# Reordering the prologue of an adaLN transformer block and moving two LayerNorm batches into its first large product

### What does this kernel compute?

```python
# x (8, 256, 512) f32; weights of the attention part are NF4 codes with scales per 64, plus rank-16 LoRA
mod = (silu(c) @ wmod).reshape(8, 6, 1, 512)          # sa, ca, ga, sb, cb, gb; ga, gb pushed away from 0
h  = layernorm(x) * (1 + ca) + sa
# attention part, no softmax: everything is linear in h
attn = (lin(h, Wq) + lin(h, Wk) + lin(h, Wv)) / 3
x1 = h + lin(attn, Wo)
d  = lin(silu(lin(x1, Wg)) * lin(x1, Wu), Wd)         # 14 tiles of 128 hidden columns
x  = x + ga * (x1 + d)
h  = layernorm(x) * (1 + cb) + sb
x  = x + gb * ffn(h)                                  # dense f16 weights
# lin(x, W, A, B) = x @ dequant(W).T + (x @ A.T) @ B.T
```

### What does the change do?

Loads: the first unit's codes come in two halves, with the first square in two halves as well; the LoRA block is loaded ahead of the scales, the first modulation weights ahead of the second unit's codes, the MLP's first codes ahead of its scales. VectorE copies the second pair of modulation columns ahead of the third unit's linear step. The last product of the fourth unit comes in four pieces, and each of the three sums on TensorE waits for its own piece. Batch 2 is modulated after the last fold and batch 3 behind the first x1 tile (with its transposes in PSUM banks 4 and 5, between x1 tiles); the moments of batches 4 and 5 and VectorE's first MLP linear step and product come after M1's low halves. Batches 5 and 7 are modulated by VectorE (`ln_modulate`, new there), and ScalarE only copies their high half (`ln_high`).

```diff
--- before.py
+++ after.py
@@ -158,6 +158,8 @@
         fold_bank = bank[0:4]
 
         def ln_bank(L):
+            if isinstance(L, int) and L == 3:
+                return bank[4:6]
             if isinstance(L, int) and 4 <= L < NB:
                 return bank[2:4]
             return bank[6:8]
@@ -170,6 +172,7 @@
             sem, ["scq_in", "mod_done", "row_done", "modT_ready", "clamp_step", "gates_out"])
         wmod_in = [sem(f"wmod_in{n}") for n in range(6)]
         codesA_in = [sem("codesA_in0"), sem("codesA_in1")]
+        codes_half, tail_used = sem("codes_half"), sem("tail_used")
         sco_in = [sem("sco_in0"), sem("sco_in1")]
         codes_in = [sem("codes_in0"), sem("codes_in1")]
         scales_in = [sem("scales_in0"), sem("scales_in1")]
@@ -251,12 +254,13 @@
                                  .rearrange("p a n -> p (a n)")).then_inc(sco_in[int(first > 0)], 16)
 
             sp.dma_start(csT.rearrange("p k b -> p (k b)"), cond).then_inc(cond_in, 16)
-            load_codes_a(0)
+            sp.dma_start(codesA[:, 0, 0:NU // 2], codes_a[0, :, 0:NU // 2]).then_inc(codes_half, 16)
+            sp.dma_start(codesA[:, 0, NU // 2:NU], codes_a[0, :, NU // 2:NU]).then_inc(codesA_in[0], 16)
             sp.dma_start(sc_q.rearrange("p t s -> p (t s)"), scales_qkv).then_inc(scq_in, 16)
+            sp.dma_start(lora_raw, lora).then_inc(lora_in, 16)
             load_scales_o(0, 1)
-            sp.dma_start(lora_raw, lora).then_inc(lora_in, 16)
+            load_wmod(0)
             load_codes_a(1)
-            load_wmod(0)
             load_scales_o(1, 4)
 
             sp.wait_ge(lora_split, 2)
@@ -288,10 +292,10 @@
             load_codes_a(3)
             load_x(4)
             load_x(5)
+            load_codes(0)
             sp.wait_ge(mod_done, 6)
             load_scales(0)
             load_scales(1)
-            load_codes(0)
             load_x(6)
             load_x(7)
             load_codes(1)
@@ -437,6 +441,14 @@
                 act.activation(dst, dst if again else codes, ACT.Square, bias=bias, scale=scale).then_inc(sq_ready, 1)
 
             def square_a(u, i):
+                if (u, i) == (0, 0):
+                    f, scale, bias, _ = SQUARES[0]
+                    act.wait_ge(codes_half, 16)
+                    act.activation(sq_a(f, 0)[:, 0:NU // 2], codesA[:, 0, 0:NU // 2], ACT.Square, bias=bias, scale=scale)
+                    act.wait_ge(codesA_in[0], 16)
+                    act.activation(sq_a(f, 0)[:, NU // 2:NU], codesA[:, 0, NU // 2:NU], ACT.Square, bias=bias,
+                                   scale=scale).then_inc(sq_ready, 1)
+                    return
                 if i == 0:
                     act.wait_ge(codesA_in[u % 2], 16 * (u // 2 + 1))
                 square(u, i, sq_a(SQUARES[i][0], u), codesA[:, u % 2])
@@ -468,6 +480,9 @@
                                           scale=modT[:, bass.ds(b, 1), kind + 4 + k],
                                           bias=modT[:, bass.ds(b, 1), kind + k])
                 last.then_inc(ln_mod, 1)
+                ln_high(L, b, dst, hmod)
+
+            def ln_high(L, b, dst, hmod):
                 act.wait_ge(ln_mod, L + 1)
                 view4 = dst[:, bass.ds(2 * b, 2)].rearrange("p j a k n -> p a k j n")
                 act.activation(view4[:, 0], hmod.rearrange("p k (j n) -> p k j n", j=2), ACT.Copy).then_inc(ln_hi, 1)
@@ -497,8 +512,8 @@
                     if i == 5 and u == 2:
                         act.wait_ge(lora_out, 64)
                         ln_modulate(0, 0, 0, hT, hmod1)
-                if u > 1:
-                    ln_modulate(u - 1, u - 1, 0, hT, hmod1)
+                    if i == 2 and u == 3:
+                        ln_modulate(1, 1, 0, hT, hmod1)
             for i in range(3):
                 square_m(0, 0, i, codesZ)
             attn_high(3)
@@ -507,7 +522,7 @@
             for ht in range(KT):
                 act.wait_ge(fold_done, ht + 1)
                 act.activation(M1T[:, ht, 0], fold_bank[ht], ACT.Copy, scale=MS / (3.0 * WS * WS)).then_inc(m_hi, 1)
-            ln_modulate(3, 3, 0, hT, hmod1)
+            ln_modulate(2, 2, 0, hT, hmod1)
 
             def x1_high(tg, k):
                 i = 4 * tg + k
@@ -516,14 +531,15 @@
                                ACT.Copy, scale=1.0 / MS).then_inc(x1_hi, 1)
 
             x1_high(0, 0)
+            ln_modulate(3, 3, 0, hT, hmod1)
+            x1_high(0, 1)
             square_m(0, 0, 5, codesZ)
-            x1_high(0, 1)
             ln_modulate(4, 4, 0, hT, hmod1)
             x1_high(0, 2)
             x1_high(0, 3)
             square_m(0, 0, 6, codesZ)
             x1_high(1, 0)
-            ln_modulate(5, 5, 0, hT, hmod1)
+            ln_high(5, 5, hT, hmod1)
             x1_high(1, 1)
             square_m(0, 0, 7, codesZ)
             x1_high(1, 2)
@@ -532,7 +548,7 @@
             ln_modulate(6, 6, 0, hT, hmod1)
             x1_high(2, 0)
             x1_high(2, 1)
-            ln_modulate(7, 7, 0, hT, hmod1)
+            ln_high(7, 7, hT, hmod1)
             x1_high(2, 2)
             square_m(1, 1, 0, codesZ)
             x1_high(2, 3)
@@ -648,6 +664,10 @@
                 acc, sq = accA[:, u % 2], sq_a(f, u)
                 if f < NF - 1:
                     product(u, f, acc, sq).then_inc(sq_used, 1)
+                elif u == 3:
+                    for m in range(3):
+                        product(u, f, acc[:, m * H:(m + 1) * H], sq[:, m * H:(m + 1) * H]).then_inc(tail_used, 1)
+                    product(u, f, acc[:, 3 * H:4 * H], sq[:, 3 * H:4 * H]).then_inc(sq_used, 1)
                 else:
                     product(u, f, acc[:, 0:3 * H], sq[:, 0:3 * H]).then_inc(qkv_acc, 1)
                     product(u, f, acc[:, 3 * H:4 * H], sq[:, 3 * H:4 * H]).then_inc(sq_used, 1)
@@ -695,14 +715,21 @@
                 dve.wait_ge(ln_stat, 2 * c + 2)
                 dve.tensor_scalar(varpe[:, 0:n], moments[:, 0:n, 1], EPS, None, ALU.add).then_inc(ln_var, 1)
 
+            def ln_stats(c, j):
+
+                b = 2 * c + j
+                dve.wait_ge(x_in[b % 4], 16 * (b // 4 + 1))
+                dve.bn_stats(stats[:, 2 * j], xin[:, b % 4, 0])
+                last = dve.bn_stats(stats[:, 2 * j + 1], xin[:, b % 4, 1])
+                if j == 1:
+                    last.then_inc(ln_stat, 1)
+
             def ln_first(c):
-
-                for b in (2 * c, 2 * c + 1):
-                    dve.wait_ge(x_in[b % 4], 16 * (b // 4 + 1))
-                tiles = [xin[:, (2 * c + t // 2) % 4, t % 2] for t in range(4)]
-                for t in range(4):
-                    last = dve.bn_stats(stats[:, t], tiles[t])
-                last.then_inc(ln_stat, 1)
+                ln_stats(c, 0)
+                ln_stats(c, 1)
+                ln_moments(c)
+
+            def ln_moments(c):
                 dve.wait_ge(ln_stat, 2 * c + 1)
                 wait(dve, ln_xn, 4 * c)
                 for t in range(4):
@@ -711,6 +738,14 @@
                 dve.wait_ge(ln_stat, 2 * c + 2)
                 dve.tensor_scalar(neg_mean, moments[:, :, 0], -1.0, None, ALU.mult)
                 dve.tensor_scalar(varpe, moments[:, :, 1], EPS, None, ALU.add).then_inc(ln_var, 1)
+
+            def ln_modulate(L, b, hmod):
+                dve.wait_ge(ln_T, L + 1)
+                wait(dve, ln_lo, L)
+                for k in range(KT):
+                    last = dve.tensor_scalar(hmod[:, k], ln_bank(L)[k // 2][:, (k % 2) * SEQ:(k % 2 + 1) * SEQ],
+                                             modT[:, b, 4 + k:5 + k], modT[:, b, k:k + 1], ALU.mult, ALU.add)
+                last.then_inc(ln_mod, 1)
 
             def ln_normalise(c, tiles, dst):
 
@@ -743,10 +778,9 @@
                 dve.wait_ge(clamp_step, 4 * c + 4)
 
             linear_a(0)
-            product_a(0, 0)
             dve.wait_ge(lora_split, 1)
             dve.scalar_tensor_tensor(lora_lo, lora_raw, LS, lora_hi, ALU.mult, ALU.subtract).then_inc(lora_split, 1)
-            for f in range(1, NF):
+            for f in range(NF):
                 product_a(0, f)
             linear_a(1)
             product_a(1, 0)
@@ -757,9 +791,9 @@
             product_a(1, 2)
             product_a(1, 3)
             product_a(1, 4)
+            mod_columns(1)
             linear_a(2)
             product_a(2, 0)
-            mod_columns(1)
             ln_first(1)
             product_a(2, 1)
             attn_low(1)
@@ -768,17 +802,16 @@
             product_a(2, 4)
             linear_a(3)
             product_a(3, 0)
-            mod_row(4)
             product_a(3, 1)
             attn_low(2)
+            product_a(3, 2)
+            mod_row(4)
+            product_a(3, 3)
             mod_row(5)
-            product_a(3, 2)
-            ln_first(2)
-            product_a(3, 3)
             product_a(3, 4)
-            linear_m(0, 0, codesZ)
-            product_m(0, 0, 0)
+            ln_stats(2, 0)
             attn_low(3)
+            ln_stats(2, 1)
 
             for ht in range(KT):
```

(30 more changed lines are left out.)

### What does the profiler show before the change?

How to read it: one execution, slowest core, us unless ns; L and a number is a source line. 1 busy time by engine, 2 the same in 40 slices (tenths; PEclk the granted TensorE clock), 3 DMA queues, 4 the chain that set the end, 5 groups by cost and what they waited for, 6 DMA issues and landing times.

```text
span 910.7 us, 12782 instructions
## 1 busy us (share of the span) xinstructions
PE 866.1 (95%) x4178; PEld 415.6 (46%) x4178; DVE 486.5 (53%) x503; ACT 465.5 (51%) x544; POOL 216.8 (24%) x166
## 2 busy tenths in 40 slices
PE   2958799999999999999999999999999999999998
PEld 2833354444444445444444444454444444444443
DVE  4878755899988600068889627884112222212112
ACT  8869877887888711148888412224322311320320
POOL 2322631222222100022222211323311321320330
PEclk9979899999999999999999999999999999999999
DMA  8942402204222100023320402222001001001001
GB/s 297 345 95 56 152 1 70 70 1 141 69 69 70 36 0 0 0 65 80 97 73 0 162 36 85 88 70 104 0 24 46 0 12 58 0 12 58 0 0 46
DMA packets 19612, 58.83 MB, mean 65 GB/s; under 512 B 3824, under 2 KB 5744, under 8 KB 17920
## 3 DMA queue, kind: packets, MB, share of 16 engines
q1 hardware_dynamic: 19584, 58.46, 20.2%
HBM read 53.52 MB, written 4.93 MB: 64 GB/s over the span
## 4 chain that ended last, share of the span: by engine, by line
PE 55%; issue 9%; POOL 0%; DVE 0%; ACT 0%; POOLq 0%; DVEq 0%; ACTq 0%
PE bank L1121 20%; PE lora_bank L1138 11%; PE bank L933 8%; PE bank L935 8%; PE bank L934 8%; PE bank L1068 1%; POOL constants_region L363 0%; PE lora_bank L980 0%; DVE scratch_region L823 0%; PE lora_bank L982 0%; DVE weights_region L891 0%; POOL x_region L376 0%; DVE weights_region L894 0%; ACT hidden_region L483 0%; ACT z_region L592 0%
## 5 line engine op out<-in xcount | busy, mean ns | idle before, releaser
L381 POOL TENSOR_TENSOR hidden_region<-scratch_region,hidden_region 128x512 f32 x112 | 142.0, 1268 | 513.5 <-ACT hidden_region L483 513.5
L823 DVE SCALAR_TENSOR_TENSOR scratch_region<-bank,scratch_region 128x512 f32<-128x512 f32 x112 | 77.4, 691 | 269.5 <-PE bank L1121 146.1
L1121 PE MATMUL bank<-x_region,dequant_region 128*128 (+1 forms) x896 | 194.2, 379 | 0.6 <-DVE scratch_region L823 0.6
L933 PE MATMUL bank<-x_region,weights_region 128*128 128x512 f16 x448 | 169.8, 379 | 1.6 <-DVE weights_region L674 1.6
L934 PE MATMUL bank<-x_region,weights_region 128*128 128x512 f16 x448 | 169.8, 379 | 0.0
L935 PE MATMUL bank<-x_region,weights_region 128*128 128x512 f16 x448 | 169.8, 379 | 0.0
L628 DVE SCALAR_TENSOR_TENSOR dequant_region<-dequant_region 128x1536 f32<-128x1536 f32 x70 | 154.4, 2206 | 3.1 <-ACT dequant_region L437 0.7
L483 ACT ACTIVATE hidden_region<-scratch_region 128x512 f32 (+1 forms) x112 | 70.4, 629 | 165.6 <-DVE scratch_region L823 165.5
L1121 PEld LDWEIGHTS bank<-x_region,dequant_region 128*128 x896 | 87.6, 98 | 106.3 <-issue 1.0
L437 ACT ACTIVATE dequant_region<-dequant_region 128x1536 f32<-128x1536 f32 (+1 forms) x68 | 105.5, 1555 | 0.0
L437 ACT ACTIVATE dequant_region<-z_region 128x1536 f32<-128x1536 int32 (+1 forms) x61 | 96.4, 1589 | 6.6 <-DMA z_region<-in_codes_m 4.2
(11 more groups left out here) (114 smaller groups left out, 851.9 us busy)
## 6 DMA issues: line engine op xcount, KB each, us to landing
dequant_region<-in_scales_m SPq DMA_DIRECT2D x28, 384.0 KB, 5.2
z_region<-in_codes_m SPq DMA_DIRECT2D x9, 768.0 KB, 6.6
z_region<-in_codes_a SPq DMA_DIRECT2D x4, 1024.0 KB, 6.8
z_region<-in_x SPq DMA_DIRECT2D x8, 512.0 KB, 5.8
weights_region<-in_x SPq DMA_DIRECT2D x8, 512.0 KB, 3.5
weights_region<-gates SPq DMA_DIRECT2D x16, 256.0 KB, 3.6
out<-weights_region SPq DMA_DIRECT2D x16, 256.0 KB, 2.0
down_weights_region<-in_codes_m SPq DMA_DIRECT2D x5, 768.0 KB, 6.6
```

The source lines that it names most:

```text
L381: pool.tensor_tensor(dst[:, 1], hidden_row[:, s], dst[:, 0], ALU.subtract).then_inc(hid_lo, 1)
L823: dve.scalar_tensor_tensor(hidden_row[:, s], up_bank[s], scale, hidden_row[:, s], ALU.mult, ALU.mult)\
L933: pe.matmul(dst, lhs[0], rhs[0], start=first, stop=False)
L1121: last = pe.matmul(bk.rearrange("p (t n) -> p t n", t=4), F_gu[:, 2 * i + s, g, k * P:(k + 1) * P], h2T[:, bass.ds(4 * tg, 4), a, k], star ...
```

### How fast was the old version?

| | us |
|---|---|
| median of 3 runs | 912.5 (912.28 to 912.9) |
| profiled execution, its time | 912.49 |
| profiled execution, its span | 910.7 |
| PE busy / DVE / ACT / POOL | 866.1 / 486.5 / 465.5 / 216.8 |
| stretch 60 to 108 us: PE / DVE / ACT / POOL busy | 33.62 / 35.52 / 43.56 / 21.34 |
| stretch 108 to 157 us (x1 stage): PE / DVE / ACT / POOL busy | 48.30 / 29.87 / 37.67 / 14.71 |

### What was predicted before the run?

The prediction took ScalarE and VectorE to pace the kernel before the x1 stage and TensorE from then on. Its sum was 912.5 - 8.5 (earlier start) + 9 (longer stage) = 913.0 us, range 909 to 917.

### Did it help?

The edit hardly moved the run time (+0.46%).

The changed kernel takes 917.75 us (median of 7 runs, 915.72 to 919.49) against 912.9 us before: ratio 1.0046, 95% interval 1.0032 to 1.0059. It is 4.85 us slower. The execution that was profiled took 915.72 us (912.49 before) and has a span of 913.9 us (910.7 before); it is the fastest of the seven, so its trace shows 3.2 of the 4.85 us.

A forecast was written before the change was run, and what follows sets the result against it.

The forecast's parts named there:

- Earlier start, 8.5 us: Start of the x1 stage, 108.04 us before: claimed to come 8.5 us earlier.
- The column copy that came too late: VectorE's second column copy, ahead of the x1 stage: claimed to come about 4.7 us earlier, ending TensorE's 5.44 us idle time.
- 6.7 of the 8.5 us: ScalarE's last square of the prologue: claimed 6.7 us sooner, through the earlier column copy and earlier modulation weights.
- Longer stage, 9 us: The x1 stage: claimed 9 us longer through eight more transposes (1 us) and waits of some 5.3 and 3 us.
- this chain: In x1, moments, power, normalisations, low halves and modulations up to batch 5's transposes: 17.5 us, against 12.2 for TensorE alone.
- the four normalisations of batches 4 and 5: On GpSimd inside the x1 stage, after the power: claimed to take 3.03 us.
- The power: On GpSimd in x1, after the moments some 2 us in: claimed 2.98 us; nearer 1 us in the faster case.
- the wait: TensorE in x1 ahead of the transposes of batch 5: claimed some 5.3 us.
- The second wait, 3 us for batch 6: In x1, batch 6 claimed to wait another 3 us, since VectorE modulates batch 5 behind statistics and a product.

### Why was the prediction wrong?

The forecast was 913.0 us with a range of 909 to 917: x1 8.5 us earlier, the x1 stage 9 us longer. Measured: 917.75 us against 912.9, ratio 1.0046 (1.0032 to 1.0059).

**The main cause.** The LayerNorm steps that the change moves into the x1 stage form a chain of handovers longer than TensorE's own work there, and the longer stage costs more than the earlier start gives. In the profiled execution x1 starts 8.15 us earlier (99.89 instead of 108.04 us) but lasts 58.06 instead of 46.81 us, 11.25 us more; TensorE stands idle for 7.33 us in it ahead of the transposes of batch 5, and the stretch to those of batch 6 takes 3.21 us more than before. The split by experiment: the front part alone (order of the loads, earlier column copy, last product in pieces) takes 908.7 against 912.99 us and leaves the stage at 46.80 us; the LayerNorm part alone takes 924.75 us, with a stage of 58.0 us.

**What makes the chain long.** Two things, each taken away alone and then together:

| | stage, us | idle before batch 5's transposes, us | median, us |
|---|---|---|---|
| changed kernel | 58.06 | 7.33 | 917.75 |
| VectorE's first MLP linear step and product ahead of the stage, its second product two low halves later | 54.36 | 3.72 | 912.73 |
| second buffer for modulated batches | 52.76 | 2.03 | 914.81 |
| both | 50.16 | none | 909.53 |

GpSimd's power and four normalisations took 7.74 us beside VectorE's linear step and two products, 4.03 us with none of the three beside them. And with one buffer each batch's modulation waits until GpSimd has taken the low half of the one before it. A third link is that GpSimd gets the moments of batches 4 and 5 only in the stage. With the statistics and moments computed earlier, ahead of the last two products, the chain from batch 2's modulation to batch 5's transposes was 5 us shorter, but x1 started 4.85 us later and batch 5 was transposed at 119.41 instead of 119.59 us, so the time was no better (918.72 us).

**Earlier start, 8.5 us: right as a sum.** 8.15 us measured. The column copy that came too late (first fold idle for 5.44 us) was the right wait: the first fold now starts at 47.93 instead of 54.09 us. But the forecast put 6.7 of the 8.5 us down to the column copy and the loads; the front part alone starts x1 4.16 us earlier, and the rest comes only with the LayerNorm work taken out of the stretch. That the sum fits so well is partly luck.

**Longer stage, 9 us: the mechanism right, the size short.** The forecast had the stage wait for this chain, and it does. The step that failed is the price of one link, the four normalisations of batches 4 and 5. The forecast took 3.03 us, from a row beside which VectorE was idle but for one operation that reads PSUM; in x1 they took 5.30 us, because VectorE's MLP products, with both tensors in SBUF, ran beside them. GpSimd's timeline of the kernel before has all sizes, 5.06 us beside one product of VectorE, 3.02 us beside none, 7.30 us beside two and a linear step:

```profile
38.91 5.06 POOL L370 TENSOR_SCALAR z_region<-z_region,constants_region 128x512 f32<-128x512 f32 x4
...
60.24 3.02 POOL L370 TENSOR_SCALAR z_region<-z_region,constants_region 128x512 f32<-128x512 f32 x4
...
96.68 7.30 POOL L370 TENSOR_SCALAR z_region<-z_region,constants_region 128x512 f32<-128x512 f32 x4
```

So 2.27 us were missing in this link. The power took 2.44 us, 0.54 less than the 2.98 priced, and it began 2.28 us into the stage instead of 2; the wait was forecast at 5.3 us and measured 7.33. With the two measured terms the sum is 912.5 - 8.15 + 11.25 = 915.6 us, and the profiled execution took 915.72. The median lies 2.0 us above that, and those 2.0 us are not explained by this step. With VectorE's linear step and products moved aside the kernel took 912.73 us, near the 913.0 forecast, but by other terms: there x1 started 6.71 us earlier than before and the stage was 7.55 us longer.

**The second wait, 3 us for batch 6: right in time, not in form.** Between the transposes of batches 5 and 6 the changed kernel needs 9.44 us, the kernel before 6.23: 3.21 us more. Only 0.33 us of it is idle, since TensorE ran at a granted clock of 0.50 after its first wait. VectorE finished modulating batch 5 only at 128.87 us, so the low clock cost nothing there. This wait stays in the kernel with both edits (2.91 us); no run put the modulation of batch 5 back on ScalarE, so what its move to VectorE costs by itself is not shown.

**Open.** The median is 2.0 us above the profiled execution, the fastest of seven, and no trace shows where. A candidate is the start. The first unit's six sums on TensorE took 3.22 us in that execution and 4.33 to 4.35 us in the profiled executions of three kernels that are the same up to there (with the moments early; with the first MLP product early; with that and the second buffer). By the third unit's sums those three were 1.19 to 1.76 us behind it. In the kernel with the second buffer alone the sums took 3.32 us, and there too the profiled execution is far below the median (910.63 against 914.81 us). If the other six executions start like those three, x1 starts some 1.2 to 1.8 us less early than the 8.15 us above, which would be most of the 2.0 us; this is an estimate that no run tests.

### What carries over to other kernels?

Work moved from a stage that waits into a stage that TensorE bounds is free only while its chain of handovers, not its busy time, fits: write the chain down link by link, with every reuse of a shared buffer as a link. Price each link by rows in which the other engines do what they will do beside it, and where the trace has one instruction at three durations, find out what ran next to each before choosing one. Test the parts of a compound change apart: here one part was worth 4.3 us and the other cost 11.8, and together they cost 4.85, not 7.5, since they are not independent.

### What did the runs show of the hardware?

In these runs GpSimd and VectorE slow each other when VectorE reads two operands from SBUF. Four normalisations took 5.30 us beside VectorE's products (1.76 and 1.75 us) and 3.02 us without them. It goes the other way too: in the run with the second buffer and the first MLP product early, the second product, beside GpSimd's low halves, took 4.21 us on VectorE's timeline; the third kept 1.75 us, and the normalisations that it overlapped took 3.96:

```profile
109.94 4.21 DVE L645 SCALAR_TENSOR_TENSOR dequant_region<-dequant_region 128x1536 f32<-128x1536 f32 x1
...
119.43 1.75 DVE L645 SCALAR_TENSOR_TENSOR dequant_region<-dequant_region 128x1536 f32<-128x1536 f32 x1
```

By the Trainium skill, page "SBUF — State Buffer", section "Who interferes with whom", a VectorE instruction with two SBUF inputs contends with a GpSimd instruction that reads SBUF; the ports that the two share are called an exclusive lock there, and the order of issue decides which of the two is blocked. The traces agree: the extra 2.28 us (5.30 against 3.02) is near the time that VectorE's two products lie inside the normalisations (104.72 to 105.53 and 106.13 to 107.88 us, 2.56 us together), and VectorE's low halves of x1, which read one operand from PSUM, stayed at 0.68 or 0.69 us beside GpSimd.

In these runs a fall of TensorE's clock cost time only where nothing else was being waited for. After 7.33 us of idleness the granted clock was 0.50 (1.2 GHz) from 119.4 to 125 us in the changed kernel, and this was hidden behind VectorE's modulation of batch 5. In the run with the early moments the clock fell after a later wait instead (0.50 from 129 to 134 us), with nothing behind it to hide it, and the rest of the stage, from the transposes of batch 6, took 31.84 us against 28.92.
